# Gated cross-attention and routed feed-forward on eight cores: SP's copies of the query highs moved ahead of the late weights, and a one-column product widened to 128 columns

## Chip, cores and metric

The kernel runs on the 8 cores of one Trainium2 chip. Each core works on 128 of the 1024 tokens by itself; nothing is exchanged between cores. The metric is the device time of one execution in microseconds (us), that of the slowest core.

## What is computed

Two gated blocks on x (4 batches of 256 tokens, width 128), with a context of 512 rows a batch. The helpers and weights' set-up are left out:

```python
def xattn(x, context, ...):
    xn, cn = layer_norm(x, ln_g, ln_b), layer_norm(context, cln_g, cln_b)
    q = (xn @ Wq).reshape(b, n, 16, 64).transpose(0, 2, 1, 3) * 64 ** -0.5
    k, v = split(cn @ Wkv)                       # one head of 64, shared by all 16 query heads
    out = softmax(q @ k.T) @ v
    out = out.transpose(0, 2, 1, 3).reshape(b, n, 1024) @ Wo
    ff = xn @ Wff1
    h, gate = ff[..., :512], ff[..., 512:]
    return out + silu(gate) * h @ Wff2

def moe(x, ...):                                 # 8 experts in 4 groups, 2 groups and 4 experts a token
    scores = sigmoid(x @ gate_w.T)
    cw = normalised top-4 weights of the experts in the 2 best groups, times 2.5
    y = einsum('eni,eih->enh', silu(einsum('nh,ehi->eni', x, Wg)) * einsum('nh,ehi->eni', x, Wu), Wd)
    return einsum('enh,ne->nh', y, cw) + mlp(x, Wg_s, Wu_s, Wd_s)

x = x + tanh(g_xattn) * xattn(_layernorm(x), ctx, ...)
x = x + tanh(g_ffn) * moe(_layernorm(x), ...)
```

## The kernel before, in words

Every engine has its own program, written out by hand, and waits on semaphores. A core holds 128 tokens on the partitions. The 16 heads are worked on in 8 units of two heads, the 512 context rows in 4 tiles of 128.

Scores are computed at more than half precision from halves: a query in f32 is split into a high part in f16 and a low part in f16 (the rest). Tile qa has the highs in partitions 0 to 63 and the lows in 64 to 127; qb has the highs again in 0 to 63 and, in partition 64, the row of maxima of the scores over the context, which is taken off through a row of -1 in kb. For one half of the context of one unit (a "chunk" n, 16 of them), scores(n) runs two matmuls at line 299 (ka by qa) and two at line 310 (kb by qb) into one PSUM bank, from which ScalarE takes the exponentials (exponentiate), GpSimd the low part of these, and TensorE the product with the values (outputs, lines 345 to 349).

The queries are projected in three batches of units, QBATCH = (0 to 1), (2 to 4), (5 to 7). For each batch, ScalarE writes the highs into qa (query_highs, line 490) and raises qh_ready; VectorE writes the lows (line 663). The highs of batch 0 are copied into qb by GpSimd (line 228). Those of batches 1 and 2 are copied by two DMAs on SP's queue (line 201), 96 KB each, behind waits on qh_ready; each raises a semaphore of its own, qb_copied. scores(4) is the first that reads batch 1, scores(10) the first that reads batch 2; both wait at line 306, between the line 299 and line 310 matmuls.

SP issues in this order: the two halves of the context (line 188), wq (189), a wait until wq has landed, wf1 (192), wof2, which is Wo and Wff2 in one tile (193), wgus, the experts' gate and up weights (194), wd and wds, the down weights (195, 196), then the two copies (201), and at the end the output (204). wof2 is first read in block_feed_forward (line 381, a wait on ld_o at 378), late in the loop over units; wgus after attention, wd and wds at the very end.

The maxima: row_scores(u) computes the scores of a unit without the correction (line 245, 512 columns each), VectorE reduces them to one maximum a token and head (mx, line 669), and rows_of_maxima(u) turns the column of 128 maxima into a row: a matmul whose stationary operand is the one column of mx and whose moving operand is the identity of 128 columns in f16 (line 285, recorded at line 245, that of the helper mm). ScalarE copies the row from partition 0 of PSUM bank 6 (bC) into partition 64 of qb (line 495) and raises crow_ready, on which line 310 waits too.

In the trace, "warm" products at line 245 are matmuls on a tile of zeros that the kernel issues while nothing else is to be done on TensorE.

Of the kernel before, what the change touches and what calls it, by code (L numbers as in the profile page):

```python
# [5 lines left out]
P = 128  # L6
# [11 lines left out]
def flamingo_gated_moe(nc, x, ctx_in, par, wq_d, wf1_d, wof2_d, wgus_d, wd_d, wds_d, out, dims):  # L18

    J, H, DH, FF, E, I = dims["J"], dims["H"], dims["DH"], dims["FF"], dims["E"], dims["I"]  # L20
    DIM = x.shape[1]
# [28 lines left out]
    with ExitStack() as stack:  # L50
        def sb(name, shape, dt=F32):
            return stack.enter_context(nc.sbuf_tensor(name, shape, dt))

        def sem(name):
            return stack.enter_context(nc.semaphore(name))
# [7 lines left out]
        bC, bX = bank[6], bank[7]  # L63
# [16 lines left out]
        wof2 = sb("wof2", [P, UNITS + FT, DIM])  # L80
        wgus = sb("wgus", [P, 2 * E * I + 2 * I + E])
        wd = sb("wd", [P, EP, DIM])
        wds = sb("wds", [I, DIM])
# [3 lines left out]
        ident16 = sb("ident16", [P, P], F16)  # L87
# [20 lines left out]
        mx = sb("mx", [P, H], F16)  # L108
# [21 lines left out]
        sg, us, h = sb("sg", [P, E, I]), sb("us", [P, EP, I]), sb("h", [P, E, I])  # L130
# [10 lines left out]
        ld_o, ld_g, ld_d = sem("ld_o"), sem("ld_g"), sem("ld_d")  # L141
# [40 lines left out]
        @block.sync  # L182
        def _(sp):

            c_t = ctx_in.rearrange("(p t) d -> p t d", t=JT)
            for half in range(2):
                ts = slice(half * CT, (half + 1) * CT)
                sp.dma_start(cs[:, ts, :], c_t[:, ts, :]).then_inc(ld_c[half], 16)  # L188
            sp.dma_start(wq[:, :], wq_d).then_inc(ld_q, 16)

            sp.wait_ge(ld_q, 16)
            sp.dma_start(wf1[:, :], wf1_d).then_inc(ld_f, 16)
            sp.dma_start(wof2[:, :, :], wof2_d.rearrange("p (k d) -> p k d", d=DIM)).then_inc(ld_o, 16)
            sp.dma_start(wgus[:, :], wgus_d).then_inc(ld_g, 16)
            sp.dma_start(wd[:, :, :], wd_d.rearrange("p (k d) -> p k d", d=DIM)).then_inc(ld_d, 16)
            sp.dma_start(wds[:, :], wds_d).then_inc(ld_d, 16)

            for i in range(1, len(QBATCH)):
                hs = slice(2 * QBATCH[i][0], 2 * QBATCH[i][1])
                sp.wait_ge(qh_ready, i + 1)  # L200
                sp.dma_start(qb[0:DH, hs, :], qa[0:DH, hs, :]).then_inc(qb_copied[i - 1], 16)

            sp.wait_ge(out_ready, 1)
            sp.dma_start(out, outt[:, :]).then_inc(stored, 16)
            sp.wait_ge(stored, 16)
# [37 lines left out]
        def _(pe):  # L243
            def mm(o, l, r, start=True, stop=True):
                return nc.tensor.matmul(o, l, r, start=start, stop=stop)  # L245
# [32 lines left out]
            def rows_of_maxima(u):  # L278
                pe.wait_ge(mx_ready, u + 1)
                if u >= 1:  # L280
                    pe.wait_ge(crow_ready, u)
                else:
                    pe.wait_ge(ql_ready, 1)
                for h in range(2):
                    last = mm(bC[0:1, h * P:(h + 1) * P], mx[:, 2 * u + h:2 * u + h + 1], ident16[:, :])
                last.then_inc(crow_done, 1)

            def scores(n):
# [113 lines left out]
            for t in range(JT):  # L402
                last = mm(b_v[:, t * DH:(t + 1) * DH], cnT[:, t * P:(t + 1) * P], pars[:, C_V:C_V + DH])
# [3 lines left out]
            project_queries(1)  # L407
            project_queries(2)
            rows_of_maxima(0)
            row_scores(1)  # L410
            scores(0)
            pe.wait_ge(vl_ready, 1)
            for u in range(UNITS):
                if u < UNITS - 1:
                    scores(2 * u + 1)
                    if u == 0:
                        feed_forward(0)
                    rows_of_maxima(u + 1)
                    if u + 2 < UNITS:
                        row_scores(u + 2)  # L420
                    else:
                        block_feed_forward(range(FF_EARLY))
                    scores(2 * u + 2)
                    if u == 0:
                        feed_forward(1)
                    if u >= 2:
                        transpose_output(u - 2)
                if u >= 1:
                    outputs(u - 1)
                if u == UNITS - 2:  # L430
                    scores(2 * u + 3)
            u = UNITS - 1
# [25 lines left out]
            for half in range(2):  # L458
                pe.wait_ge(hc_ready, half + 1)
                for i in range(EP // 2):  # L460
                    e0 = half * EP + 2 * i
                    last = nc.tensor.transpose(b_hT[half][:, i * P:(i + 1) * P],
                                               hc[:, e0:e0 + 2, :].rearrange("p e i -> p (e i)"), ident[:, :])
# [4 lines left out]
            for p in range(EP):  # L468
# [8 lines left out]
                last = mm(b_d[:, 0:DIM], hT[:, p, :], wd[:, p, :], start=(p == 0), stop=(p == EP - 1))  # L477
# [354 lines left out]
```

## Time and profile before

| | us |
|---|---|
| three runs | 53.11, 53.18, 55.93 |
| median | 53.18 |
| span of the profiled execution, slowest core (7) | 53.0 |
| spans of its eight cores | 49.9 to 53.0 |
| PE, ACT, DVE busy on core 7 | 45.7, 37.2, 30.3 |

The profile is of one execution. Its span goes from the first to the last instruction of a core; no other time of that execution is given. PE is TensorE's matmuls, PEld its weight loads, DVE VectorE, ACT ScalarE, POOL GpSimd, SP SyncE; a q behind a name is the engine's issuing of DMAs. The granted clock is that of TensorE, 1.00 for the full 2.4 GHz and 0.50 for 1.2 GHz. "issue" as the releaser of a wait means that the profile shows nothing that ended it. Matmul names end a digit early: wf is wf1, wof is wof2.

### The profile page before, as it was taken

The page shows a single profiled execution, that of the slowest core. Times are in us where ns is not written, and L with a number is a line of the kernel's source. Part 1 is how long each engine was busy: PE and PEld are TensorE (multiplying, and loading weights), DVE is VectorE, ACT ScalarE, POOL GpSimd, SP SyncE. Part 2 cuts the span into 40 slices and gives each one's busy share as a digit, 9 for nine tenths or more (in the row PEclk, how much of TensorE's full clock was granted, in tenths as well). Part 3 has the DMA queues.
Part 4 walks back from the last instruction along what each step waited for, and adds up shares of the span by engine and source line. Part 5 has one row for each costly group of instructions (what it writes and reads, how often), then busy time and mean ns, then how long its engine had stood idle before and what let it go on. Part 6 is the DMA issues. An engine that isn't in the chain of part 4 may idle for free.

```text
span 53.0 us, 1158 instructions; the slowest of 8 cores (49.9 to 53.0 us)
## 1 busy us (share of the span) xinstructions
PE 45.7 (86%) x417; PEld 30.8 (58%) x417; DVE 30.3 (57%) x85; ACT 37.2 (70%) x83; POOL 19.1 (36%) x30
## 2 busy tenths in 40 slices
PE   3999869899989907999999999999999879968910
PEld 1333259794939307469594848799998263415800
DVE  3027941998999893362384839716330725887220
ACT  0733775999999984778399999999782099935000
POOL 4700000400055967556819797962600000050000
PEclk9999999999999999855999999999999999999999
DMA  0399801899789710000000000000000000000001
GB/s 0 90 205 120 285 25 31 278 272 227 163 330 373 122 27 0 0 0 0 0 0 0 19 0 0 0 6 12 0 0 0 0 0 0 0 0 0 0 0 50
DMA packets 1685, 3.49 MB, mean 66 GB/s; under 512 B 208, under 2 KB 1040, under 8 KB 1680
## 3 DMA queue, kind: packets, MB, share of 16 engines
q1 hardware_dynamic: 1392, 3.25, 24.9%
q10 hardware_dynamic: 288, 0.17, 1.0%
q8 instruction: 3, 0.05, 0.4%
q14 instruction: 2, 0.02, 0.1%
HBM read 3.16 MB, written 0.07 MB: 61 GB/s over the span
## 4 chain that ended last, share of the span: by engine, by line
PE 56%; ACT 12%; DMA 11%; DVE 7%; issue 7%; SPq 1%; DVEq 0%
PE ps L245 25%; DMA wq<-in_wq 11%; PE ps L310 7%; PE ps L299 6%; PE ps L347 4%; PE ps L345 4%; PE ps L349 4%; ACT L575 2%; ACT L543 2%; DVE mx L669 2%; DVE qa L663 2%; PE ps L361 2%; PE ps L342 2%; ACT qa L490 2%; SPq L188 1%
## 5 line engine op out<-in xcount | busy, mean ns | idle before, releaser
L235 POOL TENSOR_TENSOR pl<-p,ph 128x512 f16<-128x512 f32 x14 | 16.1, 1156 | 11.9 <-ACT ph L509 11.3
L669 DVE TENSOR_REDUCE mx<-ps 128x2 f16<-128x1024 f32 x8 | 9.8, 1225 | 3.6 <-PE ps L245 3.5
L507 ACT ACTIVATE p<-ps 128x512 f32<-128x512 f32 x16 | 9.7, 607 | 1.2 <-PE ps L310 1.0
L245 PE MATMUL ps<-warm 128*16 128x512 f16 x28 | 8.5, 464 | 0.9 <-POOL warm L210 0.9
L509 ACT ACTIVATE ph<-ps 128x512 f16<-128x512 f32 x15 | 9.1, 608 | 0.0
L310 PE MATMUL ps<-qb,kb 65*128 65x256 f16 x32 | 6.4, 281 | 1.7 <-issue 1.7
L345 PE MATMUL ps<-vm,ph 128*128 128x65 f16 x60 | 6.9, 200 | 0.0
L347 PE MATMUL ps<-vm,ph 128*128 128x64 f16 x60 | 6.9, 202 | 0.0
L349 PE MATMUL ps<-vm,pl 128*128 128x65 f16 x60 | 6.9, 199 | 0.0
L299 PE MATMUL ps<-qa,ka 128*128 128x256 f16 x32 | 6.5, 287 | 0.0
L345 PEld LDWEIGHTS ps<-vm,ph 128*128 128x128 f16 x60 | 6.0, 102 | 0.2
L245 PEld LDWEIGHTS ps<-warm 128*16 128x16 f16 x28 | 2.7, 105 | 5.7 <-issue 3.1
L347 PEld LDWEIGHTS ps<-vm,ph 128*128 128x128 f16 x60 | 5.9, 102 | 0.1
L349 PEld LDWEIGHTS ps<-vm,pl 128*128 128x128 f16 x60 | 5.9, 104 | 0.0
L245 PE MATMUL ps<-ka,qa 128*128 128x512 f16 x16 | 5.2, 411 | 0.1
L310 PEld LDWEIGHTS ps<-qb,kb 65*128 65x128 f16 x32 | 2.9, 102 | 3.0 <-issue 2.5
L299 PEld LDWEIGHTS ps<-qa,ka 128*128 128x128 f16 x32 | 2.9, 103 | 2.0 <-issue 0.5
L663 DVE TENSOR_TENSOR qa<-ps,qa 64x384 f16<-64x384 f32 (+1 forms) x6 | 3.1, 511 | 1.4 <-ACT qa L490 1.3
L495 ACT ACTIVATE qb<-ps 1x256 f16<-1x256 f32 x8 | 3.0, 372 | 1.3 <-PE ps L245 1.1
L676 DVE RECIPROCAL rden<-ps 128x2 f32<-128x2 f32 x8 | 1.4, 170 | 4.3 <-PE ps L349 4.2
L240 POOL TENSOR_TENSOR h<-sg,us 128x256 f32<-128x256 f32 x1 | 0.8, 757 | 8.5 <-ACT sg L579 8.5
L500 ACT ACTIVATE oT<-ps 128x128 f32<-128x128 f32 x8 | 2.2, 281 | 1.6 <-PE ps L361 1.6
(118 smaller groups left out, 76.1 us busy)
## 6 DMA issues: line engine op xcount, KB each, us to landing
wof<-in_wof SPq DMA_DIRECT2D x1, 768.0 KB, 8.2
wgus<-in_wgus SPq DMA_DIRECT2D x1, 580.0 KB, 10.0
wq<-in_wq SPq DMA_DIRECT2D x1, 512.0 KB, 6.0
wf<-in_wf SPq DMA_DIRECT2D x1, 512.0 KB, 4.2
cs<-in_ctx SPq DMA_DIRECT2D x2, 128.0 KB, 3.3
wd<-in_wd SPq DMA_DIRECT2D x1, 256.0 KB, 9.3
qb<-qa SPq DMA_DIRECT2D x2, 96.0 KB, 6.9
pars<-in_par ACTq DMA_DIRECT2D x1, 103.0 KB, 3.8
```

The lines of the kernel that those rows point to most:

```text
L235: nc.gpsimd.tensor_tensor(pl[:, n % PSLOTS, :], p32[:, n % PSLOTS, :], ph[:, n % PSLOTS, :], ALU.subtract).then_inc(pl_ready, 1)
L245: return nc.tensor.matmul(o, l, r, start=start, stop=stop)
L299: nc.tensor.matmul(o[:, i * 2 * P:(i + 1) * 2 * P], ka[:, k0:k0 + P], qa[:, hs, :], start=(i == 0), stop=False, skip_group_check=True)
L310: last = nc.tensor.matmul(o[:, i * 2 * P:(i + 1) * 2 * P], kb[:, k0:k0 + P], qb[:, hs, :], start=False, stop=True, skip_group_check=True)
L345: nc.tensor.matmul(o[:, ones], ph[:, n % PSLOTS, c0:c0 + P], vm[:, t, 0:OW], start=first, stop=False, skip_group_check=True)
L347: nc.tensor.matmul(o[:, h * OW:h * OW + DH], ph[:, n % PSLOTS, c0:c0 + P], vm[:, t, OW:VW], start=False, stop=False, skip_group_check=True)
L349: last = nc.tensor.matmul(o[:, ones], pl[:, n % PSLOTS, c0:c0 + P], vm[:, t, 0:OW], start=False, stop=end, skip_group_check=True)
L495: nc.scalar.activation(qb[DH:OW, 2 * u:2 * u + 2, :], bC[0:1, 0:2 * P].rearrange("p (h q) -> p h q", h=2), ACT.Copy).then_inc(crow_ready, 1)
L507: last = nc.scalar.activation(p32[:, n % PSLOTS, :], bank_of(n), ACT.Exp, scale=SM_SCALE)
L509: last = nc.scalar.activation(ph[:, n % PSLOTS, :], bank_of(n), ACT.Exp, scale=SM_SCALE)
L663: last = nc.vector.tensor_tensor(qa[DH:P, hs, :], o[h * DH:(h + 1) * DH, :, :], qa[0:DH, hs, :], ALU.subtract)
L669: nc.vector.tensor_reduce(mx[:, hs], bM, AX_X, ALU.max).then_inc(mx_ready, 1)
```

## The change

On SP the loop with the two copies is moved up, to behind wf1 and ahead of wof2, wgus, wd and wds. In rows_of_maxima the stationary operand is the column of mx read 128 times over (a step of zero), so that the product is 128 equal rows of 128 maxima in place of one row.

```diff
@@ sync
             sp.wait_ge(ld_q, 16)
             sp.dma_start(wf1[:, :], wf1_d).then_inc(ld_f, 16)
+
+            for i in range(1, len(QBATCH)):
+                hs = slice(2 * QBATCH[i][0], 2 * QBATCH[i][1])
+                sp.wait_ge(qh_ready, i + 1)
+                sp.dma_start(qb[0:DH, hs, :], qa[0:DH, hs, :]).then_inc(qb_copied[i - 1], 16)
             sp.dma_start(wof2[:, :, :], wof2_d.rearrange("p (k d) -> p k d", d=DIM)).then_inc(ld_o, 16)
             sp.dma_start(wgus[:, :], wgus_d).then_inc(ld_g, 16)
             sp.dma_start(wd[:, :, :], wd_d.rearrange("p (k d) -> p k d", d=DIM)).then_inc(ld_d, 16)
             sp.dma_start(wds[:, :], wds_d).then_inc(ld_d, 16)
-
-            for i in range(1, len(QBATCH)):
-                hs = slice(2 * QBATCH[i][0], 2 * QBATCH[i][1])
-                sp.wait_ge(qh_ready, i + 1)
-                sp.dma_start(qb[0:DH, hs, :], qa[0:DH, hs, :]).then_inc(qb_copied[i - 1], 16)
@@ rows_of_maxima
-                    last = mm(bC[0:1, h * P:(h + 1) * P], mx[:, 2 * u + h:2 * u + h + 1], ident16[:, :])
+                    last = mm(bC[:, h * P:(h + 1) * P], mx[:, 2 * u + h:2 * u + h + 1].broadcast_to([P, P]), ident16[:, :])
```

SP's instructions, from wf1 to the last of the copies or loads (names: out<-in; - is before, + after):

```order
 L192 DMA wf<-in_wf 128x1024
-L193 DMA wof<-in_wof 128x1536
-L194 DMA wgus<-in_wgus 128x1160
-L195 DMA wd<-in_wd 128x512
-L196 DMA wds<-in_wds 64x128
-L201 DMA qb<-qa 64x768 x2
+L197 DMA qb<-qa 64x768 x2
+L198 DMA wof<-in_wof 128x1536
+L199 DMA wgus<-in_wgus 128x1160
+L200 DMA wd<-in_wd 128x512
+L201 DMA wds<-in_wds 64x128
```

The two copies go from behind the four loads to ahead of them; the line numbers of the four loads rise by five.

TensorE's instructions about the first product of maxima (rows_of_maxima(0), whose stationary operand is mx and whose moving operand is the identity):

```order
 L245 MATMUL ps<-ka,qa 128x512 x2
 L245 MATMUL ps<-xnT,wq 128x128 x6
-L245 MATMUL ps<-ident,mx 1x128 x2
+L245 MATMUL ps<-ident,mx 128x128 x2
 L245 MATMUL ps<-ka,qa 128x512 x2
 L299 MATMUL ps<-qa,ka 128x256 x2
```

Nothing moves on TensorE: the pair of products keeps its place and writes 128 rows in place of one. So do the other seven pairs. VectorE's, ScalarE's and GpSimd's programs are the same.

## Rows read from the trace of the kernel before

**Rows 1.** Cores: span and mean granted TensorE clock of four cores.
```profile
core 1: 51.3 us, clock 1.000
...
core 3: 50.4 us, clock 0.989
...
core 6: 49.9 us, clock 0.991
core 7: 53.0 us, clock 0.965
```

**Rows 2.** Chain that ended last, core 7: start us, us, what.
```profile
18.57 1.65 issue
20.22 0.38 PE ps L310 x2
```

**Rows 3.** Timeline of SP's queue, core 7: start us, us of issuing, what.
```profile
7.66 0.33 SPq L192 DMA_DIRECT2D wf<-in_wf  x1
8.03 0.43 SPq L193 DMA_DIRECT2D wof<-in_wof  x1
...
10.10 0.55 SPq L196 DMA_DIRECT2D wds<-in_wds  x1
12.58 1.87 SPq L201 DMA_DIRECT2D qb<-qa  x2
```

**Rows 4.** DMA issues, core 7: KB each, median us to landing; the copies' spread last.
```profile
wof<-in_wof SPq DMA_DIRECT2D x1, 768.0 KB, 8.2
...
qb<-qa SPq DMA_DIRECT2D x2, 96.0 KB, 6.9
...
out_x<-outt SPq DMA_DIRECT2D x1, 64.0 KB, 1.6
wds<-in_wds SPq DMA_DIRECT2D x1, 32.0 KB, 9.8
...
DMA to landing us min/median/max: 6.3/6.9/7.5
```

**Rows 5.** Windows, core 7: busy us by engine (instructions), granted clock, DMA share, GB/s.
```profile
18.50:20.30 1.80, 0.15 (x2) 0.11 (x2) 1.76 (x3) 1.12 (x3) 1.30 (x2) 1.00 0.09 23
...
22.00:25.00 3.00, 3.00 (x30) 2.22 (x31) 1.23 (x1) 2.44 (x6) 2.11 (x2) 0.50 0.00 0
```

**Rows 6.** Timeline, first line 310 matmuls of scores(4): core 1, then core 3.
```profile
19.98 0.38 PE L310 MATMUL ps<-qb,kb 65*128 65x256 f16 x2 [1.23 <-issue]
...
18.63 0.38 PE L310 MATMUL ps<-qb,kb 65*128 65x256 f16 x2
```

**Rows 7.** Line 310 matmuls, cores 7, 1, 3: ns min/median/max, first to last start us.
```profile
L310 PE MATMUL ps<-qb,kb x32: 269/271/421, 13.1 to 36.1; 65*128 65x256 f16 x32
...
L310 PE MATMUL ps<-qb,kb x32: 269/271/275, 13.3 to 34.5; 65*128 65x256 f16 x32
...
L310 PE MATMUL ps<-qb,kb x32: 269/271/275, 13.3 to 33.5; 65*128 65x256 f16 x32
```

**Rows 8.** Timeline, first matmuls that read wof2, core 3.
```profile
31.14 0.94 PE L245 MATMUL ps<-wof,ffT 128*128 128x128 f32 x6
```

**Rows 9.** Line 245 by operands, core 7: ns min/median/max; stationary size, moving size.
```profile
L245 PEld LDWEIGHTS ps<-warm x28: 85/91/137, 0.9 to 46.6; 128*16 128x16 f16 x28
L245 PE MATMUL ps<-warm x28: 378/382/634, 0.9 to 46.8; 128*16 128x512 f16 x28
L245 PEld LDWEIGHTS ps<-xnT,wq x16: 186/192/192, 7.7 to 11.8; 128*128 128x128 f32 x16
...
L245 PEld LDWEIGHTS ps<-ka,qa x16: 95/96/99, 10.2 to 31.1; 128*128 128x128 f16 x16
L245 PE MATMUL ps<-ka,qa x16: 376/384/634, 10.2 to 31.4; 128*128 128x512 f16 x16
L245 PEld LDWEIGHTS ps<-ident,mx x16: 79/81/83, 12.1 to 33.5; 128*1 128x1 f16 x16
```

**Rows 10.** Waits of weight loads, core 7: us in total, times, longest us.
```profile
PEld ps L245 <- DVE mx L669: 0.8, 3, 0.4
```

## The prediction

> **What bounds the kernel now.** I read the spans of the cores first, then the chain of waits, then one matmul group on several cores, the DMA issues, and last the forms of the product that is changed. The time is that of the slowest core, and in this execution that is one core out of line: core 7 has 53.0 us, cores 1, 3 and 6 have 51.3, 50.4 and 49.9 [rows 1]. So the question is what core 7 does that core 6 doesn't.
>
> The chain of waits on core 7 has a hole of 1.65 us at 18.57 us, called "issue", ahead of the line 310 matmuls at 20.22 us [rows 2]. These are the second half of scores(4), the first that read the batch of query highs that a DMA copies into qb. In the code they wait on qb_copied. The copies are issued on SP's queue from 12.58 us on, while the wof2 load was issued there at 8.03 us [rows 3]. A copy of 96 KB takes 6.9 us to land in the median, and the spread of the two is 6.3 to 7.5 us; the 64 KB store of the output, which has the queue to itself, takes 1.6 us; wds, 32 KB but last of the weights, takes 9.8 us [rows 4]. Size doesn't set these times, the place in the queue does: 12.58 + 7.5 = 20.1 us is when the first copy lands, just ahead of the matmul at 20.22 us. This is an inference from the times, as the releaser shown is only "issue".
>
> The hole has an aftermath. On core 7 PE is busy for 0.15 us of the stretch from 18.5 to 20.3 us, and in the stretch from 22 to 25 us its granted clock is 0.50, the lower of the two levels (1.2 in place of 2.4 GHz) [rows 5]. Core 1 waits too, 1.23 us at the same matmuls, and keeps clock 1.000; core 3 doesn't wait at all (line 310 at 18.63 us) [rows 1, 6]. The line 310 group dates the loss: it ends with a last start at 36.1, 34.5 and 33.5 us on cores 7, 1 and 3 [rows 7]. From scores(4) to there is 36.1 - 20.22 = 15.9 us on core 7, 34.5 - 19.98 = 14.5 on core 1, and 33.5 - 18.63 = 14.9 on core 3. So the half clock costs core 7 some 1.4 us against core 1, and a core that didn't wait runs 0.4 us slower afterwards than one that did, since the other engines didn't catch up meanwhile. From there to the end is 16.9, 16.8 and 16.9 us: the tail is the same everywhere.
>
> **The copies ahead of the weights.** Both copies now stand behind wf1 on SP, and the four weight loads behind both copies. The first copy's condition, qh_ready, came at 12.58 us; wf1 was issued at 7.66 us, 4.9 us earlier, and has nothing behind it any more [rows 3]. What a copy costs with an empty queue isn't in this trace. Bounds: 1.6 us (the 64 KB store) below, 6.3 us (the faster copy, behind the weights) above. I take 1.6 x 96/64 = 2.4 us, by the row of the lone transfer. It lands at 15.0 us then, 18.9 us at worst, and is wanted at 18.57 us on core 7. So the wait of 1.65 us goes, but for 0.3 us at the bad end. With the hole I expect the half clock to go too. What is late next is seen on core 3: nothing at this place, and the pace of 14.9 us after it.
>
> Line by line: core 7 reaches the line 310 matmuls of scores(4) at 18.57, then 14.9 and 16.9 us: 50.4 us. Core 1 reaches them at 19.98 - 1.23 = 18.75, then 14.9 and 16.8 us: 50.45 us. Core 3 is there already with 50.4 us. The slowest of eight should be about 50.5 us.
>
> **The price: late weights.** wof2 is issued when the second copy is, at 14.0 + 0.5 = 14.5 us (the two copies' issues end at 12.58 + 1.87 us) in place of 8.03 us, some 6.4 us later, and wgus, wd and wds after it. With the times to landing of before, wof2 (8.2 us) lands at 22.7 us and all of them (wds was issued 10.10 - 8.03 = 2.1 us after wof2 [rows 3], so at 16.6 us, and took 9.8 us) by 26.4 us. The first reader is block_feed_forward, at 31.14 us on core 3, a core that doesn't wait [rows 8]. That leaves 8.4 us of cover, so I cost it at nothing; were the cover gone, each us of delay would be one us of PE. SP has nothing else in this time: the output store at the end is all that is queued behind the loads.
>
> **The wide product.** 16 matmuls (two a unit, eight units) have a stationary operand of 128 equal columns in place of one, and write 128 rows of PSUM in place of one. ScalarE still reads one row, so its copy (line 495) is unchanged. The trace has this pair of sizes elsewhere: at 512 moving columns the matmul with 16 stationary columns takes 382 ns and that with 128 takes 384 ns, and their weight loads 91 and 96 ns; the one-column load takes 81 ns [rows 9]. So 96 - 81 = 15 ns more a load and 2 ns more a matmul, 16 x 17 ns = 0.27 us if all of it were on the path. Most loads run beside the matmul ahead of them; those that wait for the maxima are exposed, three on core 7 [rows 10], so 3 x 15 ns = 0.05 us. What no row shows is a stationary operand that reads one column over and over: from above the dearest 128-column load of the trace, 192 ns in f32 [rows 9], would add 16 x 111 ns = 1.8 us; below nothing, since loads only grow with the columns (81, 91, 96 ns). I take 0.05 us, by the row of the same type and size.
>
> The Trainium skill has a rule that speaks against this edit: "TensorE: Matmul & The Clock Gate", section "LDWEIGHTS (loading the stationary operand)", lets a load take the column count divided by 1.2 GHz. By it the load would go from under 1 to 107 ns, 16 x 106 ns = 1.7 us, and an estimate of the time by that page would be about 52.4 us. The trace has 81 ns for one column and 96 ns for 128, so here the rule describes the slope badly and I let the measured loads decide.
>
> **The sum.** 50.5 us of span, plus 0.05 us for the loads. The page gives the profiled execution's span, 53.0 us, and no other time of it; the median of the three runs, 53.18 us, is 0.2 us above that span and the lowest, 53.11 us, 0.1 us. So 50.55 + 0.15 = 50.7 us.
>
> **Rivals.**
> 1. The half clock comes from elsewhere. The hole is the only long idle of PE ahead of the stretch at 0.50, which speaks against; that core 1 waited 1.23 us without such a stretch shows that a small shift decides, and eight cores each may fall. Price 1.4 us: 50.7 + 1.4 = 52.1 us. Chance 0.07, half of it on either side of 2%.
> 2. The repeated column loads slowly, at the 192 ns of the f32 loads: 50.7 + 1.8 = 52.5 us. For it: no row shows such a load. Against: the f16 loads lie within 15 ns of each other. The page's rule comes out close to this. Chance 0.05.
> 3. The change doesn't do what it says, because a copy of 64 short rows inside SBUF takes 6.3 to 7.5 us by itself. Then the first copy still lands at 18.9 to 20.1 us, and the time is anything from 50.7 + 0.3 = 51.0 us to the 53.2 us of before. Against: on core 3 the first copy landed in time, and wds, a third of a copy's size, takes 9.8 us behind the weights. Chance 0.05, two fifths of it still over 2% faster.
> 4. Slower: the late weights stop PE. Place: block_feed_forward's wait for wof2 at about 31 us. It decides once wof2 lands later than 31.1 us, 16.6 us after its issue, twice the 8.2 us of before. A wait like core 7's is then made there: to be over 54.2 us, wof2 must land at about 33.3 us, 2.1 us of wait, and 1.4 us of half clock behind it: 50.7 + 2.1 + 1.4 = 54.2 us. For it: the loads of all eight cores now start in the same stretch, right as the scores run. Against: they did before too, with 8 us to spare now. Chance 0.03.
>
> **How the numbers follow.** My forecast, wait and half clock both gone, has 0.80. A measurement of this kernel can tell about 2% from no change, that is, under 52.1 us or over 54.2 us. Faster: 0.80 + 0.035 + 0.02 = 0.855, same: 0.035 + 0.05 + 0.03 = 0.115, slower: 0.03; rounded 0.85, 0.12, 0.03. The range starts at 50.1 us, where the slowest core is no later than core 6 with 49.9 us of span, and goes to 52.3 us, which takes in rival 1 and nearly rival 2.
>
> **What would show it.** Right: on every core no idle time of over 0.3 us ahead of line 310; the copies land within 4 us; the granted clock is 1.0 from 20 to 38 us on all cores; cores lie within about 0.7 us of each other; wof2 lands by 25 us with PE never idle at line 381; loads of the maxima take 95 to 100 ns. Wrong: a copy that takes over 6 us although nothing is ahead of it; PE idle at line 381 or line 440's tail on a landing; a stretch at 0.5 on some core where PE had not waited; loads of the maxima near 190 ns; or spans that still spread by 3 us with the copies in time.

## The result

The changed kernel takes 52.34 us in the median (52.25 to 52.40, 4 runs), the kernel before 53.20 us (53.11 to 55.93, 4 runs): ratio 0.984, 95% interval 0.982 to 0.9865. That is some 0.85 us faster, by 1.6%, less than the 2% that counts as faster. The prediction of 50.7 us, 50.1 to 52.3, missed.

The times come with the spans of all cores, and one line of arithmetic explains the miss:

```
                              time us   slowest span us   difference us
changed kernel, 4 runs          52.40             50.6             1.80
                                52.25             50.5             1.75
                                52.37             50.6             1.77
                                52.32             50.5             1.82
all kernels of this study and the one before, 153 executions   1.73 to 1.84
```

A time is the slowest span plus about 1.78 us. By this the kernel before at 53.2 us had a slowest span near 51.4 us, and the profiled execution with its 53.0 us was one of 54.8 us. Two executions of the kernel before that ran beside the experiments bear this out: with a slowest span of 53.0 us they took 54.74 and 54.81 us. The ratio is made of undisturbed executions alone, and an execution with a core at half clock, as that one, isn't among them.

Inside the spans the copies and the late weights went as the change says. The cores of the changed kernel, all near 50 us (against 51.3, 50.4, 49.9 and 53.0 us for cores 1, 3, 6 and 7 in [rows 1]):

```profile
core 0: 50.6 us, clock 0.993
core 1: 49.9 us, clock 0.991
...
core 3: 50.0 us, clock 1.000
...
core 6: 50.0 us, clock 1.000
core 7: 49.7 us, clock 1.000
```

SP's queue on core 0, the slowest now; the copies stand ahead of the weights, and wof2's issue has moved from 8.03 us [rows 3] to 14.83 us:

```profile
8.00 0.33 SPq L192 DMA_DIRECT2D wf<-in_wf  x1
12.92 1.86 SPq L197 DMA_DIRECT2D qb<-qa  x2
...
14.83 0.59 SPq L198 DMA_DIRECT2D wof<-in_wof  x1
...
16.42 1.71 SPq L201 DMA_DIRECT2D wds<-in_wds  x1
```

The same core's DMA issues, KB and median us to landing. A copy takes 2.1 us where it took 6.9 us on core 7 [rows 4] and 4.8 to 6.5 us on the other cores; wof2 lands at 14.83 + 7.1 = 21.9 us:

```profile
wof<-in_wof SPq DMA_DIRECT2D x1, 768.0 KB, 7.1
...
qb<-qa SPq DMA_DIRECT2D x2, 96.0 KB, 2.1
...
wds<-in_wds SPq DMA_DIRECT2D x1, 32.0 KB, 8.8
```

The timeline of TensorE on core 0: the line 310 matmuls of scores(4) without a wait, as on core 3 before [rows 6]; two chunks later a wait of 0.44 us on ScalarE's copy of a row of maxima (the prediction had no idle time of over 0.3 us ahead of line 310); and the first reader of wof2, without a wait:

```profile
18.72 0.38 PE L310 MATMUL ps<-qb,kb 65*128 65x256 f16 x2
...
21.48 0.38 PE L310 MATMUL ps<-qb,kb 65*128 65x256 f16 x2 [0.44 <-ACT qb L495]
...
31.06 0.89 PE L245 MATMUL ps<-wof,ffT 128*128 128x128 f32 x6
```

The windows of core 0 that answer to [rows 5]: TensorE busy throughout the first, clock 1.00 in the second.

```profile
18.50:20.30 1.80, 1.80 (x35) 1.54 (x34) 1.74 (x4) 1.77 (x5) 1.31 (x2) 1.00 0.98 246
...
22.00:25.00 3.00, 2.77 (x54) 2.21 (x51) 1.77 (x4) 2.95 (x8) 2.61 (x3) 1.00 0.38 138
```

What has changed hands is the bound. First the chain that ended last in the kernel before (core 7), by engine, then with the copies alone moved (core 6 of experiment 1), then in the changed kernel (core 0), and the waits of its TensorE on the row copies (us in all, times, longest):

```profile
PE 56%; ACT 12%; DMA 11%; DVE 7%; issue 7%; SPq 1%; DVEq 0%
```
```profile
PE 44%; ACT 25%; DMA 13%; DVE 6%; issue 6%; SPq 2%; DVEq 0%
```
```profile
ACT 37%; PE 29%; DMA 13%; issue 9%; DVE 6%; SPq 2%; DVEq 0%
```
```profile
PE ps L310 <- ACT qb L495: 1.1, 4, 0.4
```

ScalarE, with two exponentials of 0.61 us for nearly every chunk and a row copy of 0.37 us a unit, now sets the pace of the loop over units. It is the wide product that brings this about, not the copies: with the copies alone the chain is TensorE's by 44 to 46% on all eight cores, ScalarE has 25 to 31% of it, and TensorE waits on the row copies 0.2 us in all. This matters for the second half of the change, below. The loads of the wide product take 98 ns (81 ns with one column, [rows 9]):

```profile
L245 PEld LDWEIGHTS ps<-ident,mx x16: 96/98/101, 12.5 to 30.9; 128*128 128x128 f16 x16
L245 PE MATMUL ps<-ident,mx x16: 217/219/231, 12.5 to 31.0; 128*128 128x128 f16 x16
```

### The profile page after: what moved, and what is told of

It is laid out like the page before. It is cut to its first block, busy times and chain, and to the rows that moved or that the text cites. A ratio compares the mean times of both kernels' runs of the same rounds, so it can differ in the third digit from the quotient of the medians.

```text
span 50.6 us, 1158 instructions; the slowest of 8 cores (49.7 to 50.6 us)
## 1 busy us (share of the span) xinstructions
PE 43.7 (86%) x417; PEld 30.2 (60%) x417; DVE 30.5 (60%) x85; ACT 37.0 (73%) x83; POOL 19.0 (38%) x30
## 4 chain that ended last, share of the span: by engine, by line
ACT 37%; PE 29%; DMA 13%; issue 9%; DVE 6%; SPq 2%; DVEq 0%
PE ps L245 15%; DMA wq<-in_wq 13%; ACT p L507 12%; ACT ph L509 7%; ACT qb L495 5%; ACT qa L490 4%; ACT L543 3%; PE ps L310 2%; PE ps L342 2%; PE ps L347 2%; ACT oT L500 2%; PE ps L349 2%; PE ps L345 2%; SPq L188 2%; PE ps L462 2%
## 5 line engine op out<-in xcount | busy, mean ns | idle before, releaser
L347 PE MATMUL ps<-vm,ph 128*128 128x64 f16 x60 | 6.4, 195 | 0.0
L345 PE MATMUL ps<-vm,ph 128*128 128x65 f16 x60 | 6.3, 193 | 0.0
L349 PE MATMUL ps<-vm,pl 128*128 128x65 f16 x60 | 6.3, 192 | 0.0
L345 PEld LDWEIGHTS ps<-vm,ph 128*128 128x128 f16 x60 | 5.6, 97 | 0.1
L347 PEld LDWEIGHTS ps<-vm,ph 128*128 128x128 f16 x60 | 5.6, 97 | 0.1
L245 PE MATMUL ps<-ka,qa 128*128 128x512 f16 x16 | 4.7, 378 | 0.1
L228 POOL COPY qb<-qa 64x512 f16<-64x512 f16 x1 | 0.6, 602 | 7.1 <-ACT qa L490 7.1
L490 ACT ACTIVATE qa<-ps 64x384 f16<-64x384 f32 (+1 forms) x6 | 2.7, 448 | 0.7 <-PE ps L245 0.6
```

Of the source, the lines that this page charges most:

```text
L345: nc.tensor.matmul(o[:, ones], ph[:, n % PSLOTS, c0:c0 + P], vm[:, t, 0:OW], start=first, stop=False, skip_group_check=True)
L347: nc.tensor.matmul(o[:, h * OW:h * OW + DH], ph[:, n % PSLOTS, c0:c0 + P], vm[:, t, OW:VW], start=False, stop=False, skip_group_check=True)
L349: last = nc.tensor.matmul(o[:, ones], pl[:, n % PSLOTS, c0:c0 + P], vm[:, t, 0:OW], start=False, stop=end, skip_group_check=True)
L490: last = nc.scalar.activation(qa[0:DH, 2 * a + h:2 * b:2, :], o[h * DH:(h + 1) * DH, :, :], ACT.Copy)
```

## The experiments

Four jobs, each with the kernel before on the same chip. Ratios are to that kernel in the same job.

**1. Each half alone, and what the spans leave out.** Copies moved, product narrow:

```diff
-                    last = mm(bC[:, h * P:(h + 1) * P], mx[:, 2 * u + h:2 * u + h + 1].broadcast_to([P, P]), ident16[:, :])
+                    last = mm(bC[0:1, h * P:(h + 1) * P], mx[:, 2 * u + h:2 * u + h + 1], ident16[:, :])
```

> Only the two copies are moved ahead of the late weights; the product of maxima keeps its one column. Theory A: what lies around the spans is about 1.8 us in every kernel (52.4 against a slowest span of 50.6 us in the changed kernel), the usual run of the kernel before has a wait of 1.0 to 1.2 us and no half clock, so a slowest span near 51.4 us, and the profiled execution with 53.0 us was an unusual one. Then this kernel has a slowest span of 50.3 to 50.6 us and takes 52.2 to 52.4 us, ratio 0.98 to 0.987, and the runs of the kernel before that are taken beside it show slowest spans of 51.2 to 51.6 us at 53.1 to 53.3 us. Theory B: the runs of before at 53.1 to 53.2 us were like the profiled one (span 53.0 us, 0.2 us around it), and the changed kernel lost 1.6 us outside its spans, by the wide product or the late loads. Then the runs of before show spans near 53.0 us, and this kernel takes 50.6 us if the wide product is to blame, 52.3 us if the late loads are.

Measured: 52.70 us, ratio 0.9775 [0.9737, 0.9814], slowest spans 50.6 to 51.1 us and times 1.76 to 1.81 us above them. The kernel before in this job: the difference is 1.73 to 1.84 us in all 18 executions. Those that enter the ratio took 53.6 to 54.1 us with slowest spans of 51.8 to 52.3 us, some 0.5 us more than theory A said, on this chip; the kernel itself took 0.3 us more than it said, and its ratio is just below the expected 0.98 to 0.987. Theory B falls: neither kernel has 0.2 us around its spans. The copies alone are the gain; experiment 7 has them beside the changed kernel on one chip.

Wide product alone, the kernel before with

```diff
-                    last = mm(bC[0:1, h * P:(h + 1) * P], mx[:, 2 * u + h:2 * u + h + 1], ident16[:, :])
+                    last = mm(bC[:, h * P:(h + 1) * P], mx[:, 2 * u + h:2 * u + h + 1].broadcast_to([P, P]), ident16[:, :])
```

> Only the product of maxima reads its column 128 times; the copies stay behind the late weights. Theory A: no change, ratio 0.998 to 1.004 (16 loads of 98 in place of 81 ns, mostly beside other work), slowest span 51.2 to 51.6 us at 53.1 to 53.4 us. Theory B with the wide product to blame: 1.6 us slower, 54.8 us, with spans as before. A third theory, that the wide product keeps TensorE's granted clock up through the wait for the copy: runs of the kernel before beside it show a half clock on some core behind the wait in about half of the executions and this one in none, and its time is lower than that of before by up to 1.4 us.

Measured: 54.54 us in the median of all 12 executions, beside 54.38 us for all 18 of the kernel before; ratio 0.9992 [0.9948, 1.0036]. No change, as A said. The third theory falls too: 6 of its 12 executions had a core with a mean granted clock under 0.975, as had 8 of 18 of the kernel before. The trace also names what the prediction could only infer, the copy as the releaser of the wait; on core 7 (mean clock 0.962) the line 310 matmuls of scores(4) waited 2.16 us for it:

```profile
20.88 0.38 PE L310 MATMUL ps<-qb,kb 65*128 65x256 f16 x2 [2.16 <-DMA qb<-qa]
```

**2. How many bytes may stand ahead of the copies.** The changed kernel with wof2 back ahead of them:

```diff
             sp.dma_start(wf1[:, :], wf1_d).then_inc(ld_f, 16)
+            sp.dma_start(wof2[:, :, :], wof2_d.rearrange("p (k d) -> p k d", d=DIM)).then_inc(ld_o, 16)
             for i in range(1, len(QBATCH)):
...
-            sp.dma_start(wof2[:, :, :], wof2_d.rearrange("p (k d) -> p k d", d=DIM)).then_inc(ld_o, 16)
```

> As the changed kernel, but wof2 (768 KB) goes back to its place ahead of the copies; wgus, wd and wds stay behind them. Theory A with the wait set by the bytes ahead of the copy: wof2 has landed by about 14 us when nothing else is queued, so the first copy lands by 15 to 16 us, 2.5 us ahead of its reader, and the time is that of the changed kernel, 52.2 to 52.4 us. If every load ahead of the copy costs its part of the wait, the copy lands 1 us or more late and the time is 52.6 us or more.

Measured: ratio 0.982 [0.9773, 0.9868], 52.86 us beside 52.70 us for the copies alone in the same job, so the absolute times stood higher than expected on this chip; that 52.86 us is over the 52.6 us of the second case decides nothing, as its executions and those of the copies alone overlap. The copies landed 2.1 us (core 3) to 3.0 us (core 6) after their issue in the median, and no core shows a wait on them. On core 3 the 768 KB of wof2 had landed at 13.6 us, before the copies did; on core 0 they landed at 15.8 us, about when the first copy did. So wof2 alone doesn't hold the copies for long; what held them in the kernel before were the loads after it.

**3. A longer wait.** The kernel before with wof2 loaded once more, into a spare tile, between wds and the copies (line 310 becomes 314):

```diff
             sp.dma_start(wds[:, :], wds_d).then_inc(ld_d, 16)
+            sp.dma_start(spare[:, :, :], wof2_d.rearrange("p (k d) -> p k d", d=DIM)).then_inc(ld_s, 16)
```

> The kernel before with one more 768 KB load (wof2 again, into a tile that nobody reads) between wds and the copies. It leaves nothing out. Theory A: the copies land about 2.5 us later, so every core waits 2 to 4 us ahead of line 310 of scores(4), and behind a wait that long most or all cores show the half clock that only core 7 showed before: 53.2 + 2.5 + 1.4 = 57 us, with mean granted clocks of 0.93 to 0.97. If the half clock has nothing to do with the wait, clocks stay at 0.99 to 1.00 and the time is 55.7 us. If copies are not held by the loads ahead of them, the time stays at 53.2 us.

Measured: 59.09 us, ratio 1.0943 [1.0888, 1.0999], 2 us more than expected. On this chip the kernel before takes 0.6 us more than the 53.2 us I started from, and the slowest core of the profiled execution waits 4.4 us, more than the 2 to 4 us I allowed; the copies take 8.2 to 9.7 us to land on the eight cores. TensorE's wait on core 3, its copies, and its windows:

```profile
PE ps L314 <- issue: 4.4, 1, 4.4
```
```profile
qb<-qa SPq DMA_DIRECT2D x2, 96.0 KB, 9.7
```
```profile
20.00:22.00 2.00, 0.00 (x0) 0.00 (x0) 0.93 (x3) 0.17 (x1) 1.15 (x1) 0.95 0.82 221
22.00:24.00 2.00, 0.49 (x4) 0.40 (x5) 0.00 (x0) 0.00 (x0) 0.00 (x0) 0.50 0.10 29
24.00:26.00 2.00, 2.00 (x29) 1.64 (x27) 0.46 (x2) 1.09 (x2) 0.71 (x1) 0.50 0.03 8
```

TensorE has stood still from before 20 us on, the granted clock falls while it does, and the work behind the wait runs at 0.50. In four of the five executions all eight cores have a mean clock of 0.93 to 0.97, in the fifth seven. The half clock follows the wait.

That it comes from the extra load's bytes instead isn't ruled out by this run. A profiled execution of experiment 7 speaks against it, the version with the rows on VectorE and the narrow product: there is no extra load and the copies are early, but TensorE of core 5 waits 2.02 us for VectorE, and its clock is 0.50 behind this wait as well:

```profile
7.95 0.36 PE L393 MATMUL ps<-ident,zx 128*128 128x128 f32 x1 [2.02 <-DVE zx L630]
```
```profile
9.00:11.00 2.00, 2.00 (x9) 1.89 (x8) 0.54 (x1) 1.09 (x3) 0.00 (x0) 0.50 0.72 236
```

Not every such wait brings it: with the copies alone, in the same experiment, TensorE of core 0 waits 2.03 us for wq ahead of 8.67 us and keeps 1.00.

**4. The wait filled with work.** The kernel before with eight products on zeros at the place of the wait:

```diff
+                    if n == 4:
+                        pe.wait_ge(ff_ready, 1)
+                        for _ in range(8):
+                            mm(bO[0:WARM_ROWS, :], warm[:, :], warm[:, 0:1].broadcast_to([P, 512]))
                     pe.wait_ge(kb_ready, 1)
```

> The kernel before, with 8 products on the tile of zeros (line 245's warm kind, 512 columns, 0.215 us each at the full clock, 1.7 us in all) put between the line 299 and line 310 matmuls of scores(4), where TensorE waits for the copy. Nothing is left out. Theory: the half clock comes from TensorE standing idle there. With the hole filled no core's mean granted clock falls under 0.975 in any execution, while about half of the executions of the kernel before have such a core; cores that wait 1.2 us or more lose up to 0.5 us, so the time is that of the undisturbed runs of before to 0.5 us above, ratio 0.995 to 1.01. Rival: the half clock comes from the shift in time or from the load on the chip, then cores fall as often as before.

Measured: ratio 1.0153 [1.0094, 1.0211], above the 0.995 to 1.01 I expected. The products hold TensorE for 1.91 us on every core, where the longest wait in the profiled execution of the kernel before is 1.65 us:

```profile
18.71 1.91 PE L245 MATMUL ps<-warm 128*16 128x512 f16 x8
20.55 0.39 PE L314 MATMUL ps<-qb,kb 65*128 65x256 f16 x2
```

No core fell under 0.975 in its 4 executions, but in this job the kernel before had such a core in only 3 of 17, so four executions without one say little. Inconclusive; what carries the point is experiment 3.

**5. Queue or bytes.** The kernel before with the copies issued by ScalarE, on its own DMA queue, the weights early on SP's (the loop with the copies is taken out there, not shown; line 310 becomes 305):

```diff
                 last.then_inc(qh_ready, 1)
+                if i >= 1:
+                    hs = slice(2 * a, 2 * b)
+                    act.wait_ge(qh_ready, i + 1)
+                    act.dma_start(qb[0:DH, hs, :], qa[0:DH, hs, :]).then_inc(qb_copied[i - 1], 16)
```

> The kernel before, with the two copies issued by ScalarE on its own DMA queue behind query_highs; the late weights stay early on SP's queue, and the product stays narrow. Theory 1, order in SP's queue holds the copy: on the other queue the copy passes the weights and lands 2 to 4 us after its issue, no wait ahead of line 310 of scores(4), slowest span 50.5 to 51.2 us (ScalarE spends some time on issuing), ratio 0.975 to 0.99. Theory 2, the bytes that all queues move hold it: the copy lands 5 to 7.5 us after its issue as before, the wait and its half clocks stay, ratio 0.995 to 1.01.

Measured: ratio 1.0058 [1.0026, 1.009], in theory 2's range. On core 5 the copies have a queue of their own and still take 6.7 us:

```profile
qb<-qa ACTq DMA_DIRECT2D x2, 96.0 KB, 6.7
```
```profile
17.25 0.38 PE L305 MATMUL ps<-qb,kb 65*128 65x256 f16 x2 [0.37 <-ACT qb L494]
...
20.51 0.38 PE L305 MATMUL ps<-qb,kb 65*128 65x256 f16 x2 [0.59 <-issue]
```

On the eight cores the copies take 4.6 to 6.7 us, where they took 4.8 to 6.9 us in the kernel before. Only core 5 waits for the copy. All eight wait for ScalarE's row copy instead, 0.46 to 0.48 us ahead of the first chunk and 0.37 us ahead of the third (on cores 0, 3 and 6 of the kernel before at most 0.15 us and nothing), as ScalarE spends 0.5 us on issuing each copy. No core in the 10 executions has a mean clock under 0.975, against theory 2, by which the half clocks stay. So the ratio is no proof of theory 2; the times to landing are. An order on one queue isn't needed to hold a copy back: the bytes in flight do it. "DMA: Bandwidth & Descriptors" of the Trainium skill, section "Issuing engines are not separate DMA queues", has transfers of all issuing engines run on the same 16 DMA engines and interleave. The trace agrees, with 6.7 us on ScalarE's queue beside 6.9 us on SP's [rows 4].

**6. The bound that took over.** The changed kernel with the row copies of units 2 to 7 on VectorE (ROWS_DVE is 2; line 245 becomes 246):

```diff
@@ scalar
-                if u + 1 < UNITS:
+                if u + 1 < ROWS_DVE:
                     row_of_maxima(u + 1)
@@ vector
+            def row_of_maxima_dve(u):
+                dve.wait_ge(crow_done, u + 1)
+                nc.vector.tensor_copy(qb[DH:OW, 2 * u:2 * u + 2, :], bC[0:1, 0:2 * P].rearrange("p (h q) -> p h q", h=2)).then_inc(crow_ready, 1)
...
             for u in range(UNITS):
+                if ROWS_DVE <= u + 1 < UNITS:
+                    row_of_maxima_dve(u + 1)
                 if u + 2 < UNITS:
                     maxima(u + 2)
```

It ran beside the changed kernel itself, after which one comes:

> The changed kernel itself, beside the others and beside the kernel before. The time should be the slowest span plus 1.7 to 1.85 us in every execution, for this kernel and for the one before. If moving the copies is all of the change, its ratio lies in that of the copies alone, 0.974 to 0.982. If the wide product takes something back, it lies above 0.982.

> The changed kernel, with the row copies of units 2 to 7 (line 495, 372 ns each on ScalarE) done by VectorE just ahead of the maxima of the next unit. Theory: in the changed kernel ScalarE sets the pace of the loop over units (line 310 waits 1.1 us in all for its row copies, up to 0.44 us each). Six row copies less are 6 x 0.37 = 2.2 us off ScalarE; TensorE is busy 12.55 of 13 us there, so only the waits on it, about 1 us, can be had: spans of 49.3 to 50.0 us, 51.1 to 51.8 us, ratio 0.955 to 0.97. Rival: TensorE is the bound anyway and VectorE's copies come later than ScalarE's, then it is no faster than the changed kernel, ratio 0.975 to 0.99.

Measured: the changed kernel 52.41 us, ratio 0.9845 [0.9801, 0.9889], by what I had written a sign that the wide product takes something back; but that set ratios of two chips side by side, and on one chip experiment 7 shows nothing of it. With the rows on VectorE 51.83 us, ratio 0.9737 [0.9698, 0.9776], spans up to 50.1 us in the profiled execution. That is 0.58 us less than the changed kernel and faster than both; the gain is just short of the range I expected. TensorE now waits on VectorE's row copies, 1.0 us in two waits. The chain that ended last (core 5) is TensorE's again:

```profile
PE 43%; DVE 23%; DMA 13%; ACT 9%; issue 6%; SPq 2%; DVEq 0%
```

**7. What the wide product is worth.** On a third chip, copies alone, the changed kernel, and the version of experiment 6 with the narrow product:

> The copies moved, the product narrow, once more, now beside the changed kernel on one chip and against the same runs of the kernel before. Theory: the wide product is worth nothing, so this and the changed kernel have ratios within 0.004 of each other. Rival: the wide product costs what its loads cost, 16 x 17 ns = 0.27 us at most, then this one is lower by up to 0.005.

> The changed kernel, for the comparison with the copies alone: ratio 0.978 to 0.986, within 0.004 of the copies alone.

> The changed kernel with the row copies of units 2 to 7 on VectorE, and with the narrow product of before. If the wide product matters only through its loads, the ratio is that of the wide version, 0.97 to 0.978, to 0.004. If something in the faster kernel hangs on the wide product, it is over 0.98.

Measured: 0.9805 [0.9764, 0.9845], 0.9788 [0.974, 0.9835] and 0.9783 [0.9744, 0.9823]; medians 52.73, 52.67 and 52.66 us. In the changed kernel the wide product is worth nothing that shows. But with the narrow one the rows on VectorE are worth nothing either. The 0.9783 lies between my two cases, and the chips differed, so the three widths of that kernel ran once more on one chip:

> The changed kernel with the row copies of units 2 to 7 on VectorE, once more, beside its versions with one and with 64 columns. Theory: in the traces the narrow pair of products holds TensorE for 0.20 to 0.21 us from its start to the start of the next matmul, the wide pair for 0.11 to 0.13 us; 8 pairs make 0.7 us. In the changed kernel ScalarE sets the pace and takes it back; with the row copies off ScalarE TensorE sets the pace, and the 0.7 us show: a ratio lower by 0.008 to 0.014 than that of the one-column version. Rival: the row copies on VectorE are worth as much with either product, and the two jobs differed by chip; then the ratios agree to 0.004.

> The same with the one-column product: 0.4 to 0.7 us slower than the 128-column version if the theory holds, equal to it to 0.2 us if the rival does.

> The same with a product of 64 equal columns (64 rows of PSUM). If the shorter hold of TensorE comes only with a full 128 columns, the pair takes 0.20 us from its start to the next matmul and the time is that of the one-column version. If it grows with the columns, the pair takes about 0.16 us and the time lies in the middle. If any broadcast will do, it takes 0.12 us and the time is that of the 128-column version.

```
columns   median us   all runs us       ratio [95%]               load ns   held us
128           51.87   51.54 to 52.02    0.9778 [0.9721, 0.9835]        98      0.12
  1           52.22   52.14 to 52.50    0.9855 [0.9794, 0.9916]        81      0.21
 64           52.37   52.22 to 52.56    0.9877 [0.9822, 0.9931]       107      0.23
```

"Held" is the time from the start of a pair of products to the start of the next matmul. It is read from the timeline (0.11 to 0.13 us for the eight wide pairs); here the pair ahead of row_scores(4), with 128, 1 and 64 columns:

```profile
20.32 0.28 PE L246 MATMUL ps<-ident,mx 128*128 128x128 f16 x2
20.43 0.59 PE L246 MATMUL ps<-ka,qa 128*128 128x512 f16 x2
```
```profile
20.48 0.27 PE L246 MATMUL ps<-ident,mx 128*1 128x128 f16 x2
20.69 0.60 PE L246 MATMUL ps<-ka,qa 128*128 128x512 f16 x2
```
```profile
20.50 0.30 PE L246 MATMUL ps<-ident,mx 128*64 128x128 f16 x2
20.73 0.60 PE L246 MATMUL ps<-ka,qa 128*128 128x512 f16 x2
```

The loads of the 64-column version, longer than those of 128 columns:

```profile
L246 PEld LDWEIGHTS ps<-ident,mx x16: 105/107/109, 12.4 to 31.0; 128*64 128x64 f16 x16
```

No run of the 128-column version is as slow as the fastest with one column, though the intervals to the kernel before overlap. The difference of the medians is 0.35 us, half of the 8 x 0.09 = 0.7 us that the pairs give up, a little under what I expected. The traces have a place for the rest: TensorE waits on VectorE's row copies for 0.9 to 1.0 us in all with 128 columns, for 0.6 us with one, so 0.3 to 0.4 us are given back there. Sixty-four columns give none of it: the gain comes with the full 128. "TensorE: Matmul & The Clock Gate" of the Trainium skill has, in "Weight-path perf modes — Fast Weight Load (FWL) and DoubleRow", a faster load that is on when there are 128 weights of a type other than FP32. The runs agree with that condition, as 64 columns load in 107 ns and 128 in 98 ns, and the column read over and over doesn't spoil it. That this mode is the cause is argued from the widths; no run shows the mode itself.

## Why the prediction was wrong

**The sum.** The step that failed is the last one: "50.55 + 0.15 = 50.7 us". The span I forecast, 50.5 us, is the measured one (50.5 to 50.6 us); the term around it is 1.78 us, not 0.15 us. I had set the span of the profiled execution, 53.0 us, against the median of the three runs, 53.18 us, as if both were of one kind. They weren't: the profiled one belongs to a time of 54.8 us. The error of that term is 1.63 us, and the forecast missed by 1.64 us.

**The half clock.** "With the hole I expect the half clock to go too" was right: none of the 28 executions of the changed kernel and of the copies alone has a core with a mean clock under 0.975. My 1.4 us for it were read rightly from core 7, but they were a part of the profiled execution and not of the runs that are compared. What is compared is the wait alone, about 1.2 us on a core like core 1, of which 0.4 us are given back later by the slower pace that I had read from core 3: 0.8 us, close to the measured 0.85 us. The rows for this sum stood in the prediction. Core 1's 51.3 us, with a wait and without half clock, was the slowest of the other seven cores, and 53.18 us beside it would have told of a larger term outside the spans.

**The copies.** The wait went, and a copy takes 2.1 us where I took 2.4 us. "Size doesn't set these times, the place in the queue does" was half right: experiment 5 shows that a place in another queue doesn't help while the weights are in flight.

**The late weights** cost nothing, as forecast: wof2 landed at 21.9 us on core 0 (forecast 22.7 us) and its first reader didn't wait.

**The wide product.** The loads were sized rightly (98 against 81 ns; I had 96 and 81), but what they do was not. I added 15 ns for each exposed load; in truth TensorE is held 0.09 us less by each pair. The 512-column rows that I compared say nothing on that: those matmuls follow each other after some 0.21 us, time enough for a load of 96 ns beside them. In the changed kernel the gain is taken back by the waits on ScalarE's row copies, 0.9 to 1.4 us in all on its cores where the copies-only kernel has 0.2 us. So the 0.05 us that I took came near the nothing that shows by luck, and the "no idle time of over 0.3 us ahead of line 310" that the prediction gave as a sign of being right did not come. The rule of the Trainium skill that a load takes its columns over 1.2 GHz ("TensorE: Matmul & The Clock Gate", "LDWEIGHTS (loading the stationary operand)") would have added 1.7 us by the prediction's estimate. The measurements differ from it in size and, between 64 and 128 columns, in order, and they decide; that the estimate of 52.4 us by it is next to the measured 52.34 us is an accident. "Loads only grow with the columns", on which the prediction's lower bound rests, was wrong as well: 64 columns take 107 ns, 128 take 98 ns.

**The rivals.** None of the four happened. The nearest in time, the slow loads with 52.5 us, came near by accident: the loads took 98 ns, not 192.

## What to carry to other kernels

Before a gain is added to a time, find out what lies between a span and a time, from two executions at least, and ask whether the profiled one is of the kind that is compared: a core far out of line with the others, with a clock of its own, is a reason to take the second slowest for the sum. A small copy that a compute engine waits for should be issued ahead of bulk loads that are wanted much later, since bytes in flight hold it back from whatever queue it comes. When the engine that sets the pace gets less to do, look for the one that is next: here the wide product relieved TensorE, ScalarE took over, and nothing was gained; moving ScalarE's smallest task to an engine with room brought 0.58 us, but only together with the wide product.

## What was not expected of the hardware

A weight load of 64 columns takes longer (107 ns) than one of 128 (98 ns), and a pair of products with a stationary operand of one column holds TensorE for 0.21 us, with 128 equal columns for 0.12 us, though both stream the same 2 x 128 columns. And a copy of 96 KB inside SBUF took 6.7 us on a DMA queue of its own, where it takes 2.1 us once the weights' loads are out of its way.
